# Feed-forward of a graph layer: second product by features, bias and residual added there, the sum turned back for the norm

### What is the reference?

```python
conv = agg.reshape(n, D) + x @ Wskip + bskip
h = _ln(conv + x, g1, b1)
ffn = jax.nn.gelu(h @ Wf1 + bf1, approximate=False) @ Wf2 + bf2
return _ln(ffn + h, g2, b2)
...
x = _layernorm(x + _L1_gnn_ref(...), axis=-1)
```

### What does the change do?

The second product gives features by nodes: Wf2 is stationary and GELU's output is streamed, four products of 128x512 into one buffer. One VectorE operation adds the bias (a column) and the residual hT, which is now kept in four buffers, and writes wT to SBUF. TensorE transposes wT back, into PSUM (w_p), one step later; the statistics of w and ScalarE's normalisation read it there. zg on GpSimd, its row of g1, the bias product and the bias in bf16 parts are gone. On VectorE, the addition stands behind z and ahead of the statistics of y; before, it stood in front of y's addition. The core of the diff (the rest is the set-up of the constants):

```diff
@@ -1641,8 +1637,8 @@
                 pool.wait_ge(s_out, CI * 16)
 
 
-def nodes1(nc, sem, NG, group, geometry, x1, skipped, agg, out, half, root_d, ident, Wf1_s, Wf2_s, onesB,
-           bf2_3, g1_col, b1_col, bf1_col, g1_row, g2_row, b2n_row):
+def nodes1(nc, sem, NG, group, geometry, x1, skipped, agg, out, half, root_d, ident, Wf1_s, Wf2_s,
+           bf2_col, g1_col, b1_col, bf1_col, g2_row, b2n_row):
     F = FF // D
     with ExitStack() as part:
         def sb(name, shape, dt=F32):
@@ -1654,14 +1650,13 @@
         xs, ags = sb("n1_x", [P, U, T, D]), sb("n1_agg", [P, U, T, D])
         skips = sb("n1_skip", [P, U, T, D])
         y, z = sb("n1_y", [P, 2, T, D]), sb("n1_z", [P, S, T, D])
-        zg = sb("n1_zg", [P, S, T, D])
         xb = sb("n1_xb", [P, U, T, D])
-        hT = sb("n1_hT", [D, 2, T * P])
+        hT = sb("n1_hT", [D, S, T * P])
         act_T = sb("n1_act_T", [D, 2, F, T * P])
-        w, wn = sb("n1_w", [P, 2, T, D]), sb("n1_wn", [P, 2, T, D])
+        wT, wn = sb("n1_wT", [D, 2, T * P]), sb("n1_wn", [P, 2, T, D])
         wg = sb("n1_wg", [P, 2, T, D])
         res, o = sb("n1_res", [P, S, T, D]), sb("n1_o", [P, S, T, D])
-        zT_p, lin2_p = ps("n1_zT_p", [D, T * P]), ps("n1_lin2_p", [P, 2, T * D])
+        zT_p, lin2_p, w_p = ps("n1_zT_p", [D, T * P]), ps("n1_lin2_p", [D, T * P]), ps("n1_w_p", [P, 2, T * D])
         lin1_p = ps("n1_lin1_p", [D, F, T * P])
         norms = Norms(part, nc, sem, "n1_norms", 3)
 
@@ -1670,7 +1665,7 @@
         y_ready, z_ready, zT_p_ready = sem("n1_y_ready"), sem("n1_z_ready"), sem("n1_zT_p_ready")
         hT_ready, lin1_ready, gelu_ready = sem("n1_hT_ready"), sem("n1_lin1_ready"), sem("n1_gelu_ready")
         lin2_ready, w_ready, wn_ready = sem("n1_lin2_ready"), sem("n1_w_ready"), sem("n1_wn_ready")
-        zg_ready, wg_ready, xb_ready = sem("n1_zg_ready"), sem("n1_wg_ready"), sem("n1_xb_ready")
+        wT_ready, wg_ready, xb_ready = sem("n1_wT_ready"), sem("n1_wg_ready"), sem("n1_xb_ready")
         r_ready, o_ready = sem("n1_r_ready"), sem("n1_o_ready")
 
         def rows(psum, p, t):
@@ -1711,18 +1706,25 @@
                         for c in range(t):
                             mm = pe.transpose(zT_p[:, c * p:(c + 1) * p], z[0:p, ub % S, c, :], ident[0:p, 0:p])
                         mm.then_inc(zT_p_ready, 1)
+                    jb, ub, gb = back(j, u, 5)
+                    if works(gb, NG):
+                        p, t = geometry(gb)
+                        pe.wait_ge(wT_ready, gb + 1)
+                        if not isinstance(gb, int) or gb >= 2:
+                            pe.wait_ge(wn_ready, gb - 1)
+                        for c in range(t):
+                            mm = pe.transpose(w_p[0:p, ub % 2, c * D:(c + 1) * D], wT[:, ub % 2, c * p:(c + 1) * p],
+                                              ident[:])
+                        mm.then_inc(w_ready, 1)
                     jb, ub, gb = back(j, u, 4)
                     if works(gb, NG):
                         p, t = geometry(gb)
-                        pe.wait_ge(gelu_ready, F * gb + F)
-                        if not isinstance(gb, int) or gb >= 2:
-                            pe.wait_ge(w_ready, gb - 1)
-                        add_bias(pe, lin2_p[0:p, ub % 2, 0:t * D], onesB, bf2_3, p, t)
-                        for c in range(t):
-                            for f in range(F):
-                                mm = pe.matmul(lin2_p[0:p, ub % 2, c * D:(c + 1) * D],
-                                               act_T[:, ub % 2, f, c * p:(c + 1) * p], Wf2_s[:, f, :],
-                                               start=False, stop=(c == t - 1 and f == F - 1))
+                        if not isinstance(gb, int) or gb >= 1:
+                            pe.wait_ge(wT_ready, gb)
+                        for f in range(F):
+                            pe.wait_ge(gelu_ready, F * gb + f + 1)
+                            mm = pe.matmul(lin2_p[:, 0:t * p], Wf2_s[:, f, :], act_T[:, ub % 2, f, 0:t * p],
+                                           start=(f == 0), stop=(f == F - 1))
                         mm.then_inc(lin2_ready, 1)
                     jb, ub, gb = back(j, u, 2)
                     if works(gb, NG):
@@ -1731,10 +1733,10 @@
                         for f in range(F):
                             if not isinstance(gb, int) or gb >= 1:
                                 pe.wait_ge(gelu_ready, F * gb - F + f + 1)
-                            pe.matmul(lin1_p[:, f, 0:t * p], Wf1_s[:, f * D:(f + 1) * D], hT[:, ub % 2, 0:t * p],
+                            pe.matmul(lin1_p[:, f, 0:t * p], Wf1_s[:, f * D:(f + 1) * D], hT[:, ub % S, 0:t * p],
                                       start=True, stop=True).then_inc(lin1_ready, 1)
 
-                walk(pe, NG, 4, body)
+                walk(pe, NG, 5, body)
 
             @block.scalar
             def _(act):
@@ -1744,14 +1746,16 @@
                         p, t = geometry(gb)
                         if not isinstance(gb, int) or gb >= 2:
                             act.wait_ge(wg_ready, gb - 1)
-                        norms_apply_act(act, norms, 1, wn[:, ub % 2], w[:, ub % 2], p, t, j, u, wn_ready)
+                        norms_apply_act(act, norms, 1, wn[:, ub % 2], rows(w_p[:, ub % 2], p, t), p, t, j, u, wn_ready)
                     jb, ub, gb = back(j, u, 2)
                     if works(gb, NG):
                         p, t = geometry(gb)
                         act.wait_ge(zT_p_ready, gb + 1)
-                        if not isinstance(gb, int) or gb >= 2:
-                            act.wait_ge(lin1_ready, F * gb - F)
-                        act.activation(hT[:, ub % 2, 0:t * p], zT_p[:, 0:t * p], ACT.Identity, bias=b1_col[:],
+                        r, s = turn_of(jb, ub)
+                        if late(r):
+                            act.wait_ge(lin1_ready, F * (gb - S + 1))
+                            act.wait_ge(wT_ready, gb - S + 1)
+                        act.activation(hT[:, s, 0:t * p], zT_p[:, 0:t * p], ACT.Identity, bias=b1_col[:],
                                        scale=g1_col[:]).then_inc(hT_ready, 1)
                     jo, uo, go = back(j, u, 8)
                     if works(go, NG):
@@ -1789,15 +1793,6 @@
                             dve.wait_ge(o_ready, gc - S + 1)
                         dve.tensor_tensor(res[0:pc, s, 0:tc], wg[0:pc, uc % 2, 0:tc], xb[0:pc, uc, 0:tc], ALU.add)\
                            .then_inc(r_ready, 1)
-                    jb, ub, gb = back(j, u, 5)
-                    if works(gb, NG):
-                        pb, tb = geometry(gb)
-                        dve.wait_ge(lin2_ready, gb + 1)
-                        dve.wait_ge(zg_ready, gb + 1)
-                        if not isinstance(gb, int) or gb >= 2:
-                            dve.wait_ge(wn_ready, gb - 1)
-                        dve.tensor_tensor(w[0:pb, ub % 2, 0:tb], rows(lin2_p[:, ub % 2], pb, tb), zg[0:pb, ub % S, 0:tb],
-                                          ALU.add).then_inc(w_ready, 1)
                     if works(g, NG):
                         p, t = geometry(g)
                         dve.wait_ge(rows_in[u], (j + 1) * 48)
@@ -1806,22 +1801,32 @@
                     if works(gc, NG):
                         dve.wait_ge(r_ready, gc + 1)
                         norms_stat(dve, norms, 2, res[:, uc % S], pc, tc, u)
-                    if works(gb, NG):
+                    jb, ub, gb = back(j, u, 5)
+                    if works(gb, NG):
+                        pb, tb = geometry(gb)
                         dve.wait_ge(w_ready, gb + 1)
-                        norms_stat(dve, norms, 1, w[:, ub % 2], pb, tb, u)
+                        norms_stat(dve, norms, 1, rows(w_p[:, ub % 2], pb, tb), pb, tb, u)
                     ja, ua, ga = back(j, u, 1)
                     if works(ga, NG):
                         pa, ta = geometry(ga)
                         r, s = turn_of(ja, ua)
                         if late(r):
                             dve.wait_ge(zT_p_ready, ga - S + 1)
-                            dve.wait_ge(zg_ready, ga - S + 1)
                         dve.wait_ge(norms.ready, ga + 1)
                         for c in range(ta):
                             last = dve.tensor_scalar(z[0:pa, s, c, :], y[0:pa, ua % 2, c, :],
                                                      norms.rstd[0:pa, ua, 0, c:c + 1],
                                                      norms.shift[0:pa, ua, 0, c:c + 1], ALU.mult, ALU.add)
                         last.then_inc(z_ready, 1)
+                    jb, ub, gb = back(j, u, 4)
+                    if works(gb, NG):
+                        pb, tb = geometry(gb)
+                        dve.wait_ge(lin2_ready, gb + 1)
+                        if not isinstance(gb, int) or gb >= 2:
+                            dve.wait_ge(w_ready, gb - 1)
```

(48 more changed lines are left out.)

### What did one profiled run look like?

How to read it: one execution, slowest core, us unless ns; L and a number is a source line. 1 busy time by engine, 2 the same in 40 slices (tenths; PEclk the granted TensorE clock), 3 DMA queues, 4 the chain that set the end, 5 groups by cost and what they waited for, 6 DMA issues and landing times. The chain is left out here.

```text
span 5271.7 us, 87808 instructions
## 1 busy us (share of the span) xinstructions
PE 4047.6 (77%) x24437; PEld 3134.6 (59%) x24437; DVE 2859.1 (54%) x8287; ACT 2248.5 (43%) x4505; POOL 3895.5 (74%) x4560
## 2 busy tenths in 40 slices
PE   1402222238899997998898899976999999999998
PEld 1402222227666656888788888864666666666665
DVE  2101000015599992333333333337999999999997
ACT  0100000000088882222222222214777777777777
POOL 2777777740099997777777777766888888888887
PEclk8555555569999998999989998877999999999999
DMA  7511111139988874433333334322333333333332
GB/s 261 230 40 43 45 45 44 44 129 387 334 287 286 287 256 131 129 120 124 124 119 124 123 119 128 119 82 95 128 127 122 125 127 122 125 127 122 125 127 87
DMA packets 453513, 753.69 MB, mean 143 GB/s; under 512 B 127146, under 2 KB 140552, under 8 KB 453420
## 3 DMA queue, kind: packets, MB, share of 16 engines
q1 hardware_dynamic: 355902, 571.88, 31.8%
q0 software_dynamic: 63168, 117.46, 7.4%
q10 hardware_dynamic: 34350, 63.23, 3.2%
HBM read 504.72 MB, written 259.46 MB: 145 GB/s over the span
## 5 line engine op out<-in xcount | busy, mean ns | idle before, releaser
L1734 PE MATMUL n_lin_p<-n_hT,Wf_s 128*128 128x512 f32 x1568 | 722.5, 604 | 38.9 <-ACT n_hT L1754 37.7
L1723 PE MATMUL n_lin_p<-Wf_s,n_act_T 128*128 128x128 f32 x6256 | 752.1, 279 | 0.0
L1723 PEld LDWEIGHTS n_lin_p<-Wf_s,n_act_T 128*128 128x128 f32 x6256 | 714.7, 192 | 44.3 <-issue 44.2
L936 POOL TENSOR_TENSOR n_norms_root<-n_norms_spread,half 128x12 f32<-128x12 f32 x203 | 531.0, 2616 | 102.2 <-DVE n_norms_spread L926 102.2
L1821 DVE TENSOR_SCALAR n_z<-n_y,n_norms_rstd,n_norms_shift 128x128 f32<-128x128 f32 (+1 forms) x782 | 553.1, 766 | 49.3 <-POOL n_norms_shift L942 48.7
L1768 ACT ACTIVATE n_act_T<-n_lin_p,bf_col 128x512 f32<-128x512 f32 (+1 forms) x784 | 533.5, 682 | 91.0 <-PE n_lin_p L1734 84.2
L607 PE MATMUL e_total<-e_rows,e_same 128*128 128x128 f32 x528 | 135.7, 439 | 487.4 <-issue 298.4
L430 POOL DMA_INDIRECT e_xs<-x,e_idx x392 | 403.0, 1028 | 125.2 <-issue 117.3
L1734 PEld LDWEIGHTS n_lin_p<-n_hT,Wf_s 128*128 128x128 f32 x1568 | 282.4, 190 | 349.5 <-issue 301.1
L425 POOL DMA_INDIRECT agg<-e_att,e_idx x392 | 389.8, 994 | 124.9 <-issue 118.5
L1520 POOL DMA_INDIRECT e_xd<-x,e_idx x392 | 393.2, 1003 | 119.6 <-issue 119.6
(11 more groups left out here) (234 smaller groups left out, 10196.4 us busy)
## 6 DMA issues: line engine op xcount, KB each, us to landing
n_agg<-agg SPq DMA_DIRECT2D x390, 256.0 KB, 3.4
st_x<-in_x SPq DMA_DIRECT2D x195, 256.0 KB, 7.8
st_agg<-agg SPq DMA_DIRECT2D x195, 256.0 KB, 9.4
n_x<-in_x SPq DMA_DIRECT2D x195, 256.0 KB
x<-n_o ACTq DMA_DIRECT2D x195, 256.0 KB
e_x_rows<-x SPq DMA_DIRECT2D x195, 256.0 KB
skipped<-e_skip SPq DMA_DIRECT2D x195, 256.0 KB, 3.4
n_x<-x SPq DMA_DIRECT2D x195, 256.0 KB, 2.6
```

The costliest lines, as they stand in the source:

```text
L936: pool.tensor_tensor(n.root[:, u], n.spread[:, u], by_kind(half), ALU.pow).then_inc(n.root_ready, 1)
L1723: mm = pe.matmul(lin2_p[0:p, ub % 2, c * D:(c + 1) * D], act_T[:, ub % 2, f, c * p:(c + 1) * p], Wf2_s[:, f, :], start=False, stop=(c == t ...
L1734: pe.matmul(lin1_p[:, f, 0:t * p], Wf1_s[:, f * D:(f + 1) * D], hT[:, ub % 2, 0:t * p], start=True, stop=True).then_inc(lin1_ready, 1)
```

### How long did it take before?

| what | before |
|---|---|
| time, median of 3 runs | 5278.83 us (5277.73 to 5281.17) |
| profiled execution, its span | 5271.7 us |
| 4400 to 4800 us, in the last stage: busy us of PE, DVE, ACT, POOL | 389.82, 384.42, 309.45, 330.48 of 400 |
| granted clock of TensorE there | 1.00 |
| TensorE, one group, from 4602.80 us in the timeline: first product | 3.70 us, 8 records of 128x512 |
| its transposes of z; bias product | 0.60 us; 0.39 us |
| its second product | 3.84 us, 32 records of 128x128 |

### What happened to the run time?

The edit cost 0.54% of the run time.

The changed kernel takes 5308.55 us (median of 4 runs, 5307.93 to 5315.92) against 5279.28 us before: ratio 1.0054, 95% interval 1.0040 to 1.0068. It is slower by 29 us, where 5314 us had been forecast. The profiled executions span 5271.7 and 5307.4 us, 35.7 us apart; the profiled one of the kernel before was shorter than its timed runs.

What follows compares the result with a forecast made beforehand. The prediction took the last stage's root-to-root loop, 8.52 us, as the bound: +0.68 us for the addition, -0.48 us for the gap, net +0.20 us for 196 groups, about +39 us, less a few in set-up: 5314 us, 5268 to 5345.

Steps and rivals of the forecast that it cites:

- A loop of root, shift, z and statistics bounds the last stage: Last stage: the chain from one batched square root on GpSimd to the next, 8.52 us, closes before three nearly full engines.
- The addition costs +0.68 us in the loop: VectorE, last stage: the residual add moves from beside the root to behind z, inside the loop, adding 0.68 us.
- the gap subtraction gives back 0.48 us: VectorE, last stage: the subtraction before the next root falls from 0.65 to about 0.17 us, -0.48 us.
- net +0.20 us a step: Last stage: the loop grows by 0.20 us for each of 196 groups, about +39 us.
- The gap runs free: Last stage: with zg (1.27 us, not on the loop) deleted from GpSimd, VectorE's gap subtraction falls to about 0.17 us.
- TensorE gains little from the new form of the product: TensorE, last stage: second product 3.70 us against 3.84 plus 0.39, four transposes of 0.60 added; gain not seen.
- its need of about 8.1 us: TensorE, last stage: about 8.1 us, the limit if z ends up to 1 us sooner.
- The statistics of w, now behind a transpose, still fall beside the root: VectorE, last stage: the statistics of w wait for a transpose but still run beside the root; no size given.
- A few microseconds come back in the set-up: Set-up: fewer small loads give back a few microseconds.
- The strongest way to a faster kernel: GpSimd, last stage: last z operation slips between xb and wg, z up to 1 us sooner, about 5220 us; faster: 0.16.

### Why was the prediction right, and where a step of it missed?

The main cause: the addition of the residual was moved into the chain that sets the length of a step. A step is the distance from one batched root on GpSimd to the next, 8.41 us in the mean before and 8.58 us after. In each step the root gives the shift, VectorE makes z from it, takes the statistics of y, does a short subtraction on them (the gap subtraction), and only then the next root can start. Before, the addition of the residual ran beside the root; now it runs between z and the statistics. This move alone, made in the old kernel with its old second product, gave 5308.67 us (ratio to the kernel before on the same chip 1.0071, interval 1.0054 to 1.0088), where the whole change gave 5308.55 us (ratio 1.0054, interval 1.0040 to 1.0068). The move alone undone in the changed kernel gave 5146.81 us (0.9763). So the rest of the change is a gain that the move hides: with the addition beside the root it takes the step from 8.41 to 7.74 us, and with the addition behind z the steps are 8.57 us without it and 8.58 us with it.

Point by point:

- *A loop of root, shift, z and statistics bounds the last stage, not an engine's sum.* Right. VectorE and TensorE seemed almost full before, at 384 and 390 of 400 us, yet taking the addition out of the chain of the changed kernel cut the step by 0.84 us (8.58 to 7.74 us) with the same operations on VectorE. Only there TensorE sets the step.
- *The addition costs +0.68 us in the loop, the gap subtraction gives back 0.48 us, net +0.20 us a step.* The sizes nearly hold: in the trace after, the statistics of y stand 0.67 us behind the start of wT (the addition in its new form), and the sum behind the gap comes 0.47 us sooner than in the step that the prediction read; in the mean of 4000 to 5000 us the gap went from 0.61 to 0.18 us, 0.43 us. The mean step grew by 0.17 us, from 8.41 to 8.58 us. Times 196 that is 33 us, where the timed runs differ by 29 us.
- *The gap runs free because zg, GpSimd's product z * g1, is deleted.* This step credits the wrong edit. With zg put back into the changed kernel the gap stayed at 0.18 us and the time at 5305.86 us. In the old kernel with the addition moved, zg was also still there and the gap took 0.18 us. The moved addition pushes the gap past the end of zg, so the move pays back most of its own cost. Deleting zg was worth something where the addition stayed beside the root: there it took the old kernel from a step of 8.41 to 7.96 us (5190.02 us, with the factor g1 on the residual left out), with the gap at 0.18 us as well. Either edit alone frees the gap, so the wrong credit did not show in the total.
- *TensorE gains little from the new form of the product, its need of about 8.1 us stays under the loop's length, and the gain is not seen.* That it is not seen is right, the need is mis-sized. Where TensorE was busy for all of 400 us, its step measured 7.96 us in the old form (the old kernel with zg taken out) and 7.74 us in the new one (the changed kernel with the addition beside the root). The new form saves TensorE 0.22 us a step, transposes included, and none of it reached the time, since TensorE waited 0.56 us for hT. The prediction does not say where its 8.1 us comes from, and the group lengths in the table of the profile before do not give it: they add up to 8.53 us before and, with two products of 3.70 and two transposes of 0.60 us, to 8.60 us after, more than the loop of 8.52 us, because neighbouring groups overlap. Busy times are too long as well: 390 of 400 us of an 8.41 us step makes 8.20 us for the old form, 0.24 us too many. The Trainium skill, page "Perfetto Trace Analysis", section "Identifying the Most-Contended Engine", calls the busy time of matmuls a poor measure of how close a kernel is to its limit; this trace agrees, by those 0.24 us.
- *The statistics of w, now behind a transpose, still fall beside the root.* Right for most steps: in 102 of the 116 between 4000 and 5000 us they were done about 0.44 us before the shift started. In the other 14 VectorE came to them late, after a root of 2.27 us, but did not wait for the transposes.
- *A few microseconds come back in the set-up.* Not seen: the first root of the last stage starts at 3598.9 us before and 3599.1 us after. Over all the kernels run it lies between 3594.3 and 3601.2 us, so that a few microseconds would not stand out.
- *The strongest way to a faster kernel: z escapes wg (GpSimd's product of the second norm with g2), ends up to 1 us sooner, and the time is about 5220 us.* It did not happen by itself: z took 2.94 us. Its mechanism is real: with wg held back until z was done, z took 1.97 us and the kernel 5208.55 us. But there the step was 8.03 us because in every other step VectorE waited for TensorE; TensorE's own least step is 7.74 us. That 5208.55 us lies near 5220 us is luck in part, as the 8.1 us behind the forecast is not TensorE's need.

The total came out near because both sizes that make it up were read from rows of the old trace; one of them was credited to the wrong edit.

Why the gap and z stretch at all: in the kernel before they end just after GpSimd's operation beside them ends (the gap at 4613.43 us, zg at 4613.39 us; z at 4611.96 us, wg at 4611.88 us). Without zg beside it the gap took 0.18 instead of 0.65 us, and with wg held back z took 1.97 instead of 2.94 us. The Trainium skill, page "SBUF — State Buffer", section "SBUF: two separate sides", names a port pair that VectorE's operations with two SBUF inputs or in a two-port mode share with GpSimd, and which one side holds while the other waits. The traces agree for the gap, z, zg and wg; in which of VectorE's modes z ran, no run here shows.

### What carries over to other kernels?

Before moving work between two places on one engine, find the chain that closes from one step to the next and ask which of the two places is in it: an addition of 0.67 us was hidden beside the root, and behind z it lengthened the mean step by 0.17 us and hid all that the rest of the change was worth (8.41 to 7.74 us a step). What a neighbour on another engine costs is a matter of when the two meet, not of how long it runs: taking out zg, 1.27 us long, saved 0.45 us a step with the addition beside the root, and putting it back cost nothing where the gap came after it. An engine's least time for a step is known only from a run in which it binds.

### What did the runs show of the hardware that was not expected?

- The root on GpSimd takes 2.27 us or about 2.7 us (2.68 to 2.83). In the changed kernel it was 2.68 us at 4602.56, when VectorE's res (the addition behind the second norm, two operands in SBUF) had started at 4602.42 and was running:

```profile
4602.42 0.69 DVE L1794 TENSOR_TENSOR n_res<-n_wg,n_xb 128x512 f32<-128x512 f32 x1
4602.56 2.68 POOL L932 TENSOR_TENSOR n_norms_root<-n_norms_spread,half 128x12 f32<-128x12 f32 x1 [2.23 <-DVE n_norms_spread L922]
...
4603.03 0.70 DVE L1799 TENSOR_TENSOR n_y<-n_skip,n_agg 128x512 f32<-128x512 f32 x1
```

  It was 2.27 us where res began only after it, and 2.27 us with wT (one operand in PSUM) already running at its start, where the addition stood beside the root. So 0.41 us of the root goes with what VectorE runs when it starts. Part of that reaches the step: steps that began with a root of 2.27 us took 8.42 us in the changed kernel, the others 8.60 us; in the old kernel with only the addition moved it was 8.24 and 8.61 us.
- The root does not keep VectorE out for its whole length. y, with two operands in SBUF, ran in 0.70 us at 4603.03, inside the root of 4602.56 to 4605.24. The Trainium skill, page "SBUF — State Buffer", section "SBUF: two separate sides", says that the pair is held for the whole instruction; here the measurement differs from it for the root, though not for zg and wg, and the measurement decides.
- ScalarE's normalisation of w took 457 ns in the mean for each 128x128 from PSUM in the changed kernel, against 482 ns from SBUF in the kernel before.
